# Second norm's statistics on ScalarE, both normalisations on GpSimd, the mask's bias written into the score banks by ScalarE

### What does this kernel compute?

```python
def attention(q, k, v, mask, topk):            # topk = 64 of 77 keys
    qh, kh, vh = heads(q @ wq.T + wq_b), heads(k @ wk.T + wk_b), heads(v @ wv.T + wv_b)
    scores = einsum('bhqd,bhkd->bhqk', qh, kh) / sqrt(16)
    scores = where(mask, scores, lowest)
    scores = keep_only_the_largest(scores, topk)
    return einsum('bhqk,bhkd->bhqd', softmax(scores), vh) @ wo.T + wo_b

def feed_forward(x):                           # 4 steps over the first axis, state c
    f, i = sigmoid(x_t @ wf.T + c @ uf.T + bf), sigmoid(x_t @ wi.T + c @ ui.T + bi)
    c = f * c + i * tanh(x_t @ wc.T + c @ uc.T + bc)
    return tanh(x @ wo.T + c_final @ uo.T + bo)

x = x + tanh(g_xattn[0]) * attention(layernorm(x), ctx, ctx, mask, 64)
x = x + tanh(g_ffn[0]) * feed_forward(layernorm(x))
```

### What does the change do?

ScalarE's copy of the attention output also sums it; with the sum GpSimd forms the negative mean (`negative_mean`), ScalarE squares the centred tile and sums it (`squares`), and GpSimd works out the inverse deviation and applies it (`second_norm`). The first norm of tiles 4 and up is applied by GpSimd too (`first_norm`), as (x - mean) * inverse deviation, so two small operations for the scaled negative mean fall away there. VectorE no longer works on the second norm. ScalarE writes the mask's bias to the score banks (`mask_scores`) from the third tile on, and TensorE's `masks` leaves the slot. `state_low` moves from the end of the even slots to the odd ones, and the splitting of the weights moves one to two slots ahead.

```diff
+            def negative_mean(s):
+                at_least(pool, attn_in, s + 1)
+                at_least(pool, rstd2, s - 1)
+                pool.wait_ge(mean_b_in, ln1_group(s) + 1)
+                nc.gpsimd.tensor_scalar(nmean2[:, s % 2:s % 2 + 1], attn_sum[:, s % 2:s % 2 + 1], -1.0 / D,
+                                        mean_b[:, s:s + 1], ALU.mult, ALU.subtract).then_inc(nmean2_in, 1)
+            def second_norm(s):
+                pool.wait_ge(sq2_in, s + 1)
+                nc.gpsimd.tensor_scalar(ve2[:], sq2[:, s % 2:s % 2 + 1], 1.0 / D, EPS, ALU.mult, ALU.add
+                                        ).then_inc(ln2_eps, 1)
+                pool.wait_ge(ln2_eps, s + 1)
+                nc.gpsimd.tensor_tensor(rs2[:], ve2[:], minus_half[:], ALU.pow).then_inc(rs2_in, 1)
+                pool.wait_ge(rs2_in, s + 1)
+                at_least(pool, yT_ps, s // 2)
+                nc.gpsimd.tensor_scalar(yhat[:, s % 2], xres[:, s], nmean2[:, s % 2:s % 2 + 1], rs2[:],
+                                        ALU.add, ALU.mult).then_inc(rstd2, 1)
+            def first_norm(s):
+                at_least(pool, xT_ps, s - 1)
+                pool.wait_ge(rstd1, ln1_group(s) + 1)
+                nc.gpsimd.tensor_scalar(xhat[:, s % 2], xres[:, s], mv1[:, s, 0:1], rs1[:, s:s + 1],
+                                        ALU.subtract, ALU.mult).then_inc(xhat_in, 1)
...
@@ GpSimd, slot
                     residual(t - 2)
+                    negative_mean(t - 2)
...
                 else:
+                    if there(i - 1, IT):
+                        state_low(i - 1)
...
+                        biased_means(ln1_group(t + 5))
+                    if there(t - 2):
+                        second_norm(t - 2)
-                if there(t - 2):
-                    inverse_deviation(t - 2, mv2, ve2, rs2, nm2, ln2_var, ln2_eps, rs2_in, rstd2, yhat_in)
+                if there(t + 4):
+                    first_norm(t + 4)
...
-                if u == 0 and there(i - 1, IT):
-                    state_low(i - 1)
+                if u == 0 and there(t - 2):
+                    second_norm(t - 2)
@@ VectorE, slot
-                if there(t - 2):
-                    s = t - 2
-                    hold(dve, held, x2_in, s + 1)
-                    hold(dve, held, rstd2, s)
-                    nc.vector.bn_stats(st2[:], xres[:, bass.ds(s, 1), :]).then_inc(ln2_stat, 1)
...
-                if there(t - 2):
-                    hold(dve, held, ln2_stat, t - 1)
-                    nc.vector.bn_aggr(mv2[:], st2[:]).then_inc(ln2_var, 1)
@@ ScalarE
+            def squares(s):
+                act.wait_ge(x2_in, s + 1)
+                act.wait_ge(nmean2_in, s + 1)
+                at_least(act, ln2_eps, s - 1)
+                at_least(act, yT_ps, s // 2)
+                nc.scalar.activation(yhat[:, s % 2], xres[:, s], ACT.Square, bias=nmean2[:, s % 2:s % 2 + 1],
+                                     accum_out=sq2[:, s % 2:s % 2 + 1]).then_inc(sq2_in, 1)
+            def mask_scores(s):
+                act.wait_ge(raw_in, s - 1)
+                for a in range(3):
+                    n = min(HB, H - HB * a)
+                    m = nc.scalar.activation(s_ps[:, a, 0:n * NK].rearrange("p (h n) -> p h n", h=n),
+                                             mbias[:, s // (2 * IB):s // (2 * IB) + 1, :].broadcast_to([P, n, NK]),
+                                             ACT.Copy)
+                m.then_inc(mask_in, 1)
@@ ScalarE, slot
-                    nc.scalar.activation(attn[:], o_ps[:, D:2 * D], ACT.Copy, scale=tg[:, 0:1]).then_inc(attn_in, 1)
+                    at_least(act, nmean2_in, s - 1)
+                    nc.scalar.activation(attn[:], o_ps[:, D:2 * D], ACT.Copy, scale=tg[:, 0:1],
+                                         accum_out=attn_sum[:, s % 2:s % 2 + 1]).then_inc(attn_in, 1)
...
                     exps(i, u, (0,))
+                if u == 1 and there(t - 2):
+                    squares(t - 2)
...
-                if there(t + 4):
-                    normalise(t + 4)
+                if u == 0 and there(t - 2):
+                    squares(t - 2)
...
                 context(t - 1)
-                if there(t - 2):
-                    s = t - 2
-                    at_least(act, yT_ps, i - 1)
-                    hold(act, held, rstd2, s + 1)
-                    nc.scalar.activation(yhat[:, u:u + 1], xres[:, bass.ds(s, 1), :], ACT.Identity,
-                                         bias=nm2[:], scale=rs2[:]).then_inc(yhat_in, 1)
                 if u == 0 and there(i - 1, IT):
                     state_high(i - 1)
+                if there(t + 2):
+                    mask_scores(t + 2)
@@ TensorE
             def scores(i, v):
                 at_least(pe, q_in, i + 2)
+                at_least(pe, mask_in, 2 * i + 1 + v)
...
-                if u == 0 and there(t + 2):
-                    masks(i, 0)
-                if u == 1 and there(t + 2):
-                    masks(i, 1)
```

More of the change, by code:

```diff
@@ L170, in build @@
         st1, mv1, ve1, rs1 = sb("st1", [P, 2, 6]), sb("mv1", [P, T, 2]), sb("ve1", [P, T]), sb("rs1", [P, T])
-        nm1, nm2 = sb("nm1", [P, T]), sb("nm2", [P, 1])
-        warm = sb("warm", [P, 4 * P], BF16)
-        st2, mv2, ve2, rs2 = sb("st2", [P, 6]), sb("mv2", [P, 2]), sb("ve2", [P, 1]), sb("rs2", [P, 1])
+        nm1, mean_b = sb("nm1", [P, 4]), sb("mean_b", [P, T])
+        attn_sum, nmean2, sq2 = sb("attn_sum", [P, 2]), sb("nmean2", [P, 2]), sb("sq2", [P, 2])
+        ve2, rs2 = sb("ve2", [P, 1]), sb("rs2", [P, 1])
+        tb, warm = sb("tb", [P, 1]), sb("warm", [P, 4 * P], BF16)
         xhat = sb("xhat", [P, 2, D])
@@ L239, in build @@
         last_h_in, last_l_in = sem("last_h_in"), sem("last_l_in")
-        xhat_in, xT_ps, xT_in = sem("xhat_in"), sem("xT_ps"), sem("xT_in")
+        xhat0_in, xhat_in, xT_ps, xT_in = sem("xhat0_in"), sem("xhat_in"), sem("xT_ps"), sem("xT_in")
+        nmean2_in, sq2_in, tb_in, mean_b_in = sem("nmean2_in"), sem("sq2_in"), sem("tb_in"), sem("mean_b_in")
         q_ps, q_in = sem("q_ps"), sem("q_in")
         score_ps, raw_in, neg_in = sem("score_ps"), sem("raw_in"), sem("neg_in")
+        mask_in = sem("mask_in")
         min_in, top1_in, left_in, top2_in, top2_cut, kept_in = (
@@ L399, in first_deviations, with biased_means @@
                 pool.wait_ge(ln1_eps, n + 1)
[L400 to L405, removed]
+                if n < 2:
+                    nc.gpsimd.tensor_tensor(rs1[:, lo:hi], ve1[:, lo:hi], minus_half[:].broadcast_to([P, hi - lo]),
+                                            ALU.pow).then_inc(rs1_in, 1)
+                    pool.wait_ge(rs1_in, n + 1)
+                    nc.gpsimd.tensor_tensor(nm1[:, lo:hi], mv1[:, lo:hi, 0], rs1[:, lo:hi], ALU.mult
+                                            ).then_inc(ln1_nm, 1)
+                    pool.wait_ge(ln1_nm, n + 1)
+                    nc.gpsimd.tensor_scalar(nm1[:, lo:hi], nm1[:, lo:hi], -1.0, None, ALU.mult).then_inc(rstd1, 1)
+                else:
+                    nc.gpsimd.tensor_tensor(rs1[:, lo:hi], ve1[:, lo:hi], minus_half[:].broadcast_to([P, hi - lo]),
+                                            ALU.pow).then_inc(rstd1, 1)
+            def biased_means(n):
+                lo, hi = LN1_GROUPS[n]
+                pool.wait_ge(ln1_var, hi)
+                pool.wait_ge(tb_in, 1)
+                nc.gpsimd.tensor_scalar(mean_b[:, lo:hi], mv1[:, lo:hi, 0], tb[:], None, ALU.add
+                                        ).then_inc(mean_b_in, 1)
             def add_bias(s):
-                pool.wait_ge(xhat_in, s + 1)
+                if s < 4:
+                    pool.wait_ge(xhat0_in, s + 1)
+                else:
+                    pool.wait_ge(xhat_in, s - 3)
                 nc.gpsimd.tensor_tensor(xres[:, s], xres[:, s], tgbo[:], ALU.add).then_inc(biased, 1)
@@ L444, in slot @@
                         first_deviations(ln1_group(t + 5))
-                if there(t - 2):
-                    inverse_deviation(t - 2, mv2, ve2, rs2, nm2, ln2_var, ln2_eps, rs2_in, rstd2, yhat_in)
-                if t == 2:
+                        biased_means(ln1_group(t + 5))
[3 more added lines that the diff above has]
+                    first_norm(t + 4)
+                if t == 1:
                     weights_low(range(4))
-                if t == 3:
-                    weights_low(range(4, 8))
                 if there(t + 1):
@@ L454, in slot @@
                     divide(t - 1, 1 - u)
+                if t == 1:
+                    weights_low(range(4, 8))
                 if t == 0:
+                    for n in range(3):
+                        biased_means(n)
                     set_up_state()
@@ L762, in normalise @@
                 nc.scalar.activation(xhat[:, s % 2:s % 2 + 1], xres[:, bass.ds(s, 1), :], ACT.Identity,
-                                     bias=nm1[:, s:s + 1], scale=rs1[:, s:s + 1]).then_inc(xhat_in, 1)
```

(29 more changed lines are left out.)

### What did one profiled run look like?

How to read it: one execution, slowest core, us unless ns; L and a number is a source line. 1 busy time by engine, 2 the same in 40 slices (tenths; PEclk the granted TensorE clock), 3 DMA queues, 4 the chain that set the end, 5 groups by cost and what they waited for, 6 DMA issues and landing times.

```text
span 505.6 us, 12120 instructions
## 1 busy us (share of the span) xinstructions
PE 454.3 (90%) x3269; PEld 391.1 (77%) x3269; DVE 469.3 (93%) x3387; ACT 314.3 (62%) x666; POOL 344.5 (68%) x449
## 2 busy tenths in 40 slices
PE   7887738999999999999999999999999999699960
PEld 4555537898988888889888888888888989698860
DVE  5799988999999999999999999999999999974766
ACT  3675545666767667575767676666676766546442
POOL 6942794767786868585867767676867666627654
PEclk9955878999999999999999999999999999889995
DMA  8920000000000000000000000000000000000224
GB/s 282 297 66 0 1 2 0 2 3 2 2 1 3 2 2 0 2 3 2 1 3 2 2 2 1 1 3 3 1 2 3 1 1 2 2 1 1 85 84 166
DMA packets 12883, 13.06 MB, mean 26 GB/s; under 512 B 1168, under 2 KB 12688, under 8 KB 12816
## 3 DMA queue, kind: packets, MB, share of 16 engines
q1 hardware_dynamic: 12384, 12.25, 7.6%
q10 hardware_dynamic: 432, 0.05, 0.1%
HBM read 8.10 MB, written 4.19 MB: 24 GB/s over the span
## 4 chain that ended last, share of the span: by engine, by line
DVE 76%; PE 11%; POOL 6%; issue 3%; ACT 2%; DMA 1%; SPq 0%; DVEq 0%; ACTq 0%; POOLq 0%
DVE top L621 24%; DVE neg L627 18%; DVE kept L627 18%; DVE negmin L662 7%; PE g_ps L1116 3%; POOL wfl L363 2%; DVE xres L713 2%; DVE st L651 2%; DVE st L545 1%; PE c_ps L1220 1%; PE o_ps L1262 1%; PE s_ps L1116 1%; POOL neg L421 1%; PE pt_ps L1078 1%; DVE rden L676 1%
## 5 line engine op out<-in xcount | busy, mean ns | idle before, releaser
L621 DVE MAX8 top<-neg 128x8 f32<-128x77 f32 x1024 | 149.8, 220 | 1.6 <-POOL neg L421 1.5
L627 DVE MATCH_REPLACE8 neg<-top,neg 128x77 f32<-128x77 f32 x512 | 107.5, 220 | 0.0
L627 DVE MATCH_REPLACE8 kept<-top,neg 128x77 f32<-128x77 f32 x512 | 106.9, 220 | 0.1
L421 POOL TENSOR_TENSOR neg<-neg,negmin 128x1232 f32<-128x1232 f32 x31 | 69.8, 2252 | 49.4 <-DVE negmin L662 49.4
L1220 PE MATMUL c_ps<-vbd,probT 128*128 128x51 f32 (+2 forms) x640 | 77.1, 278 | 0.0
L1220 PEld LDWEIGHTS c_ps<-vbd,probT 128*128 128x128 f32 (+1 forms) x640 | 76.0, 196 | 0.4
L815 ACT ACTIVATE probT<-pt_ps,escale 128x512 f32<-128x512 f32 x64 | 44.4, 698 | 34.6 <-PE pt_ps L1078 34.6
L1078 PE MATMUL pt_ps<-ident,kept 128*128 128x128 f32 x320 | 49.0, 285 | 10.8 <-ACT kept L877 7.9
L416 POOL TENSOR_TENSOR xres<-xres,attn 128x256 f32<-128x256 f32 x32 | 23.6, 736 | 48.7 <-ACT attn L872 48.5
L1165 PE MATMUL s_ps<-kbd,qT 64*128 64x154 f32 (+2 forms) x320 | 55.7, 402 | 0.0
L942 ACT ACTIVATE ctxnT<-o_ps 128x256 f32<-128x256 f32 x32 | 12.3, 384 | 67.9 <-PE o_ps L1241 67.9
(11 more groups left out here) (180 smaller groups left out, 1173.4 us busy)
## 6 DMA issues: line engine op xcount, KB each, us to landing
xres<-x_dram SPq DMA_DIRECT2D x16, 256.0 KB, 4.7
out_dram<-xres SPq DMA_DIRECT2D x16, 256.0 KB, 2.2
hpre<-w_ffn_dram SPq DMA_DIRECT2D x1, 2048.0 KB, 12.3
hpre<-w_attn_dram SPq DMA_DIRECT2D x2, 256.0 KB, 4.2
brow<-brows_dram SPq DMA_DIRECT2D x1, 384.0 KB, 6.0
hpre<-ctxT_dram SPq DMA_DIRECT2D x1, 308.0 KB, 3.6
wa<-w_attn_dram SPq DMA_DIRECT2D x1, 256.0 KB, 4.5
wa<-w_attn_dram SPq DMA_DIRECT2D x8, 32.0 KB, 5.2
```

The costliest lines, as they stand in the source:

```text
L421: nc.gpsimd.tensor_tensor(neg[:, v], neg[:, v], negmin[:, v].rearrange("p (h o) -> p h o", o=1) .broadcast_to([P, H, NK]), ALU.add).then_i ...
L621: done = nc.vector.max(top[:, h], neg[:, u, h])
L627: done = nc.vector.match_replace(dst[:, u, h], top[:, h], neg[:, u, h], -BIG)
```

### How long did it take before?

| what | number |
| --- | --- |
| the profiled execution's own time | 507.35 us |
| its span | 505.6 us |
| VectorE (DVE) busy | 469.3 us, 93% |
| TensorE (PE) busy | 454.3 us, 90% |
| GpSimd (POOL) busy | 344.5 us, 68% |
| ScalarE (ACT) busy | 314.3 us, 62% |
| the chain that ended last, by engine | DVE 76%, PE 11%, POOL 6%, issue 3%, ACT 2% |
| GpSimd's subtraction of the minimum, L421 x31 | 69.8 us busy, 49.4 us idle before it |
| ScalarE's normalisations in 80 to 440 us, L929 x27 and L762 x24 | 593 and 601 ns each |

### Did it help?

The changed kernel takes 516.9 us, the median of 4 runs (515.29 to 521.13), against 509.0 us of the kernel before (median of 4, 507.9 to 510.55). It is slower; 497 us was forecast. The profiled execution has a span of 515.0 us.

What follows compares the result with a forecast made beforehand. VectorE was taken to bound the kernel, TensorE close behind. Saving 0.49 us a slot, 15.7 us over 32 slots, less 2 to 3 us for waits caused by TensorE and ScalarE, gave 497 us, range 492 to 507.

Steps and rivals of the forecast that it cites:

- The forecast gain of VectorE: Two VectorE instructions leave each slot: with 0.09 us of waiting, 0.49 us a slot, 15.7 us over 32 slots.
- VectorE gains 0.40 us a slot by losing the second norm's statistics: On VectorE, each slot loses the second norm's statistics, 0.31 us, and their aggregation, 0.09 us.
- The added 0.09 us of waiting: VectorE's wait before the second norm's statistics, for GpSimd's residual, counted as 0.09 us saved in each slot.
- All of it lies on the path as long as no other engine steps in: VectorE's whole 15.7 us saving shortens the path that sets the end, unless another engine becomes the limit.
- 2 to 3 us in all for waits that TensorE and ScalarE would cause: Deduction of 2 to 3 us from the gain, for waits that TensorE and ScalarE now cause.
- GpSimd gains under 1 us a slot and idles 1.6 us before the subtraction of the minimum: GpSimd's added work was put at under 1 us a slot, against 1.6 us idle before subtracting the minimum.
- ScalarE's mask writes of 1.4 to 1.6 us a slot mostly fit: ScalarE's new mask writes, 1.4 to 1.6 us, mostly fit its 1.9 us idle each slot before the transposed context copy.
- The strongest way to a slower end: ScalarE late for context copy and magnitudes; TensorE waits some 0.6 us more a slot than saved, becomes bound: 520 us; slower 0.09.

### Why was the prediction wrong?

The main cause, outright: the change filled GpSimd's queue, which runs in program order, in the odd slots (a slot is the work on one tile of 128 positions), so that its division of the context, the last in the queue, came 3.0 us after its input was ready, where it had been 0.15 us; TensorE waited 1.59 us for it, and the scores behind it in TensorE's queue came late to VectorE. With the division put ahead of the 2.25 us subtraction of the minimum in odd slots, and every instruction kept, the kernel took 497.04 us, 0.9703 of the kernel before, where the change as made is at 1.0166. The forecast gain of VectorE was there to be had; the order in GpSimd's queue kept it back.

- **VectorE gains 0.40 us a slot by losing the second norm's statistics: right.** Slots in which VectorE doesn't wait show it: from the first search of one slot to that of the next 13.39 us before (252.80 to 266.19 in the timeline) and 13.00 us after (259.06 to 272.06). The added 0.09 us of waiting was wrong as a term for each slot: the 2.4 us before the statistics, over 27 slots, came from a single wait.
- **All of it lies on the path as long as no other engine steps in: this condition failed.** VectorE's 26.0 us for a pair of slots, an even and an odd one, were no longer the longest loop. GpSimd's 14.25 us without a wait, then TensorE from the context's transposes to the next context product, then ScalarE's copy, mask write and gate came to 27.7 us a pair, and a pair went from 26.84 to 27.71 us. VectorE's waits are most of the 1.7 us between: 17.8 us over 13 pairs, 1.4 us each. The prediction had taken off 2 to 3 us in all for waits that TensorE and ScalarE would cause, and none for GpSimd.
- **GpSimd gains under 1 us a slot and idles 1.6 us before the subtraction of the minimum: this is the step that failed.** It gained 1.54 us a slot (393.9 - 344.5 us over 32). The prediction showed no price for its new operations, and one of them was dear: GpSimd's first norm, subtract and multiply on 128x256, took 1,246 ns, where the second, add and multiply on the same shape, took 558. At 558 ns for both, the gain would have been some 0.94 us a slot, an estimate (0.69 us less in 28 of 32 tiles). With the odd tiles adding, at 555 ns, the kernel took 507.59 us, 0.9919 of the kernel before. Besides, a mean over both slots was set against a mean slack. Nearly all the weight fell into the odd slot, because the even slot's second norm, too, now stands behind the even slot's division: added up from one pair of the timelines, GpSimd's operations between the last division and the subtraction of the minimum went from 7.78 to 10.80 us in the odd slot, where the slack was 1.93 us, and from 6.27 to 6.78 us in the even one. From VectorE's first search to the start of the subtraction, in the odd slot, it was 7.84 us before (252.80 to 260.64) and 10.57 us after (259.06 to 269.63), and the division behind it started 2.5 us later (10.32 and 12.78 us from the same search).
- **ScalarE's mask writes of 1.4 to 1.6 us a slot mostly fit: right in size (1.38 us), wrong in what they delay.** They don't overfill ScalarE, which still idles 1.6 us a slot before the context copy; with TensorE writing the mask again and ScalarE at 304.3 us busy, less than the 314.3 us before the change, the kernel still took 514.17 us, 1.0075 of the kernel before. But they stood before the tanh of the recurrent part's first gate, for which GpSimd's queue waits. Moved behind it, in even slots only, they left 510.71 us, 0.9993 of the kernel before, and a pair 0.61 us shorter.
- **The strongest way to a slower end was seen on ScalarE: the wrong engine.** It named a late context copy, which was indeed late, and made TensorE's work the bound. But the lateness came from GpSimd's division ahead of the copy, and with that division earlier TensorE, with the same work, kept up with 26.21 us a pair. That its 520 us came near is chance. The waits of VectorE name ScalarE too (10.2 us for the scores and 7.5 us for the context, between 80 and 440 us). A wait names the last link: ScalarE itself waited for TensorE, and TensorE for GpSimd.

The Trainium skill, "Perfetto Trace Analysis", section "Identifying the Most-Contended Engine", takes the engine of highest occupancy as the one to work on first. Here VectorE stayed the busiest of the engines that the section judges by occupancy (90%, GpSimd 76%, ScalarE 66%), and yet the pace was set by a loop through GpSimd: a mere exchange of two GpSimd operations, the division and the subtraction, took 4.5% off.

The Trainium skill, "Perfetto Trace Analysis", section "Optimizing Scalar/DVE Operations", warns that GpSimd and VectorE share an SBUF read port, so that moving work between them might not help. In these runs it is not what hurt: with GpSimd busy 393.9 us, VectorE's slots without a wait took 13.00 us and kept the whole gain, 0.39 us of the 0.40 us that the prediction read.

### What carries over to other kernels?

When work moves to an engine with idle time, compare the slot in which it lands, not the mean: find what stands behind it in that engine's in-order queue and who waits for that. A wait that names one engine is followed back until an engine is found that didn't wait; here that took three steps, from VectorE over ScalarE and TensorE to GpSimd, and the cure was the order of two instructions. Price an operation on its own engine by a row of the same operation, not of a similar one.

### What did the runs show of the hardware?

- On GpSimd a two-step operation with a scalar for each partition on 128x256 values of 32 bits took 1,259 ns with subtract first (scalars contiguous) and 555 ns with add first (scalars strided), in the kernel whose odd tiles add; with the layouts the other way round, in the changed kernel, it took 1,246 and 558 ns, so the layout of the scalar operand made no difference that shows. The Trainium skill, "GPSIMD Engine Reference", section "Engine selection", calls one-input work on GpSimd roughly line-rate; the add fits that better than the subtraction, which took 2.3 times as long, though no run here has the same operation on VectorE to compare. Why subtraction is slower was not tried.
- A sum that ScalarE accumulates beside its result shows as a second instruction. After the change, in ScalarE's groups:

```profile
L807 ACT ACTIVATION_READ_ACCUMULATOR yhat<-xres,nmean 128x1 f32 x26 | 5.4, 210 | 0.0
L928 ACT ACTIVATION_READ_ACCUMULATOR attn<-o_ps,tg 128x1 f32 x27 | 5.2, 192 | 0.0
```

The prediction gave these reads no term of their own. In the timeline the next instruction starts about 0.1 us after the read does (275.14 and 275.23 us), so by estimate two a slot cost some 0.2 us of ScalarE, which wasn't the bound.
